# Mask rows and loads at the head, routed rows in the fill, and the last feed-forward rows: three seams of a four-layer kernel re-ordered

## What was changed

At the head the bulk loads of `X` and `CX` are issued ahead of the mask rows, the load of `CT` moves behind the first three stacks, the scaled bias is written by ScalarE, the mask parts are cast once and copied from there, zeros and ones come from GpSimd, and ScalarE's queue issues the mask rows; the norms of batches 4 to 7 move into the first steps. The eight routed rows are combined one by one among the windows -4 to 1, and the first two projections have banks of their own. The five last windows go: their work is written between the first steps of the third attention, and six of the eight fed rows are turned in the windows.

```diff
-
-            sp.wait_ge(a_one, 1)
-            sp.dma_start(SCR1, onerow).then_inc(a_exd, 16)
-            sp.wait_ge(a_exs, 12)
-            sp.dma_start(SCRE[:, 0], exq).then_inc(a_exd, 16)
-            sp.dma_start(SCRE[:, 1], exk).then_inc(a_exd, 16)
             sp.dma_start(X[:, 2:8, :], x_cbt[:, 2:8, :]).then_inc(ld_x, 16)
...
-            sp.dma_start(CT[:, :, 0:NT], ctxT.rearrange("(k p) n -> p k n", p=128)).then_inc(ld_c, 16)
-            sp.wait_ge(a_exd, 48)
+
+        def s0_extra(eng, n, half):
+
+            p, h0 = n % 3, 8 * half
+            for e, S in enumerate((QS, KS)):
+                eng.dma_start(S[p][72:90, h0:h0 + 8, :], SCRE[n, e].rearrange("r (a t) -> r a t", a=1)
+                              .broadcast_to([18, 8, D])).then_inc(a_stk[p][half], 16)
 
...
-            for e, S in enumerate((QS, KS)):
-                sp.dma_start(S[p][72:90, h0:h0 + 8, :], SCRE[n, e].rearrange("r (a t) -> r a t", a=1)
-                             .broadcast_to([18, 8, D])).then_inc(done, 16)
+            if n >= 3:
+                s0_extra(sp, n, half)
...
-            split_out(0)
-            for half in range(2):
-                s0_stack(sp, 0, half)
-            for p in range(3):
-                sp.dma_start(KS[p][90:93, :, :].rearrange("p h t -> p (h t)"), SCR1).then_inc(a_exd, 16)
-            sp.wait_ge(a_exd, 96)
-            for n in (1, 2):
+            for n in range(3):
                 split_out(n)
                 for half in range(2):
                     s0_stack(sp, n, half)
-                if n == 1:
-                    s1_sp0(sp)
+            s1_sp0(sp)
             for n in range(1, B):
...
 
         def s0_masks(dve):
 
-            dve.memset(onerow, 1.0)
-            dve.memset(exone, 1.0).then_inc(a_one, 1)
-            dve.memset(exk.rearrange("b r t -> b (r t)").bitcast(F32), 0.0).then_inc(a_exs, 1)
             dve.tensor_scalar(exr[:, 0], msk8, -NEG, None, ALU.mult).then_inc(a_exs, 1)
             dve.tensor_scalar(exr[:, 1], msk8, NEG, -NEG, ALU.mult, ALU.add).then_inc(a_exs, 1)
             dve.tensor_scalar(exr[:, 2], msk8, -1.0, 1.0, ALU.mult, ALU.add).then_inc(a_exs, 1)
-            dve.wait_ge(a_exs, 4)
             k9 = exk.rearrange("b (w i j) t -> b w i j t", w=2, i=3)
             q9 = exq.rearrange("b (w i j) t -> b w i j t", w=2, i=3)
-
-            def put(i):
-
+            for i in range(3):
+                dve.wait_ge(a_exs, 3 + 2 * i)
+                dve.tensor_copy(expart[:, i], exr[:, 0:3]).then_inc(a_exs, 1)
+                if i < 2:
+                    dve.wait_ge(a_exs, 4 + 2 * i)
+                    dve.tensor_tensor(exr[:, 0:3], exr[:, 0:3], expart[:, i], ALU.subtract).then_inc(a_exs, 1)
+            dve.wait_ge(a_exs, 8)
+            dve.wait_ge(a_one, 2)
+            for i in range(3):
                 for w in range(2):
-                    dve.tensor_copy(q9[:, w, i], exr[:, w:w + 1].broadcast_to([8, 3, D]))
-                t = dve.tensor_copy(k9[:, 0, :, i], exr[:, 2:3].broadcast_to([8, 3, D]))
-                t.then_inc(a_exs, 1)
-
-            def rest(i):
-                for w in range(2):
-                    dve.tensor_tensor(exr[:, w], exr[:, w], q9[:, w, i, 0], ALU.subtract)
-                dve.tensor_tensor(exr[:, 2], exr[:, 2], k9[:, 0, 0, i], ALU.subtract).then_inc(a_exs, 1)
-
-            put(0)
-            dve.wait_ge(a_exs, 5)
-            rest(0)
-            dve.wait_ge(a_exs, 6)
-            put(1)
-            dve.wait_ge(a_exs, 7)
-            rest(1)
-            dve.wait_ge(a_exs, 8)
-            put(2)
-            dve.wait_ge(a_one, 1)
-            for i in range(3):
-                dve.tensor_copy(k9[:, 1, i, 0], exone).then_inc(a_exs, 1)
+                    dve.tensor_copy(q9[:, w, i], expart[:, i, w:w + 1].broadcast_to([8, 3, D]))
+                dve.tensor_copy(k9[:, 0, :, i], expart[:, i, 2:3].broadcast_to([8, 3, D])).then_inc(a_exs, 1)
+
...
-            dve.wait_ge(a_ld, 96)
-            dve.tensor_scalar(bqs, bqk[:, 0:1], float(8.0 ** -0.5), None, ALU.mult).then_inc(a_tmq, 1)
...
+                if n < 2 and h in (5, 7):
+                    for u in range(2):
+                        b = 4 + 2 * n + u
+                        if h == 5:
+                            ln_stats(dve, b, u, b)
+                        else:
+                            ln_apply(dve, b, u, b)
...
+            act.wait_ge(a_ld, 96)
+            act.activation(bqs, bqk[:, 0:1], ACT.Copy, scale=float(8.0 ** -0.5)).then_inc(a_tmq, 1)
             queries_keys(0)
             queries_keys(1)
+            act.wait_ge(a_exs, 11)
+            act.dma_start(SCRE[:, 0], exq).then_inc(a_exd, 16)
+            act.dma_start(SCRE[:, 1], exk).then_inc(a_exd, 16)
+            act.wait_ge(a_exd, 32)
+            for n in range(3):
+                for half in range(2):
+                    s0_extra(act, n, half)
+            act.wait_ge(a_one, 3)
+            act.dma_start(SCR1, onerow).then_inc(a_exd, 16)
+            act.wait_ge(a_exd, 48)
+            for p in range(3):
+                act.dma_start(KS[p][90:93, :, :].rearrange("p h t -> p (h t)"), SCR1).then_inc(a_exd, 16)
...
             split(0)
-            for n in range(2, B):
+            pool.memset(onerow, 1.0).then_inc(a_one, 1)
+            for n in (2, 3):
                 ln_rsqrt(pool, n, n % 2)
             split(1)
             for n in range(B + 3):
+                if n < 2:
+                    for u in range(2):
+                        ln_rsqrt(pool, 4 + 2 * n + u, u)
...
-                             (low, rows(lower)), (upperf, b_upper), (b2w, b_b2)):
+                             (low, rows(lower)), (upperf, b_upper), (b2w, b_b2),
+                             (CT[:, :, 0:NT], ctxT.rearrange("(k p) n -> p k n", p=128))):
                 sp.dma_start(dst, src).then_inc(b_ld, 16)
...
-            for b in range(B):
-                signal, at = b_ga[b // 2]
-                dve.wait_ge(signal, at + 32)
-                dve.scalar_tensor_tensor(out=X[:, b, :], in0=G2[:, b, 0, :], scalar=wA[:, b:b + 1], in1=X[:, b, :],
-                                         op0=ALU.mult, op1=ALU.add).then_inc(b_acc, 1)
-                dve.wait_ge(b_acc, B + 2 * b + 1)
-                dve.scalar_tensor_tensor(out=X[:, b, :], in0=G2[:, b, 1, :], scalar=wB[:, b:b + 1], in1=X[:, b, :],
-                                         op0=ALU.mult, op1=ALU.add).then_inc(b_acc, 1)
-                call = LN_FIRST + B + b
-                ln_stats(dve, call, b % 2, b, (b_acc, B + 2 * b + 2))
-                if b > 0:
-                    ln_apply(dve, call - 1, (b - 1) % 2, b - 1)
-            ln_apply(dve, LN_FIRST + 2 * B - 1, (B - 1) % 2, B - 1)
+
+        def first_half(dve, b):
+            signal, at = b_ga[b // 2]
+            dve.wait_ge(signal, at + 32)
+            dve.scalar_tensor_tensor(out=X[:, b, :], in0=G2[:, b, 0, :], scalar=wA[:, b:b + 1], in1=X[:, b, :],
+                                     op0=ALU.mult, op1=ALU.add).then_inc(b_acc, 1)
+
+        def second_half(dve, b):
+            dve.wait_ge(b_acc, B + 2 * b + 1)
+            dve.scalar_tensor_tensor(out=X[:, b, :], in0=G2[:, b, 1, :], scalar=wB[:, b:b + 1], in1=X[:, b, :],
+                                     op0=ALU.mult, op1=ALU.add).then_inc(b_acc, 1)
+            ln_stats(dve, LN_FIRST + B + b, b % 2, b, (b_acc, B + 2 * b + 2))
+
+        def routed_row(dve, b):
+            second_half(dve, b)
+            if b + 1 < B:
+                first_half(dve, b + 1)
+            ln_apply(dve, LN_FIRST + B + b, b % 2, b)
...
-            for b in range(B):
-                ln_rsqrt(pool, LN_FIRST + B + b, b % 2)
...
         HALVES = 2 * B
-        WINDOWS = range(-4, 2 * B + 5)
+        WINDOWS = range(-4, 2 * B)
         ORDER = [("attend", 0), ("attend", 1)]
         for m in range(B):
             ORDER += [("attend", m + 2)] * (m + 2 < B) + [("feed", m)]
         LN23 = {what: i for i, what in enumerate(ORDER)}
+        FED = 6
+        TURNS23 = []
+        TURNED = {}
+        for k in range(B + 1):
+            TURNS23 += [("attend", k - 1)] * (0 <= k - 1 < B) + [("feed", k - 3)] * (0 <= k - 3 < FED)
+            TURNED[k] = 2 * B + len(TURNS23)
+        TB23 = {what: 2 * B + i + 1 for i, what in enumerate(TURNS23)}
+        FEED_BANK = [7] * FED + [6] * (B - FED)
 
...
+        QK_BANK, V_BANK = ([4 * (n == 1) + i for n in range(B)] for i in range(2))
+
         def s23_pe(pe):
-            def project(n):
-                pe.wait_ge(tb_ev, 2 * B)
-                if n > 0:
+            def project_context(n):
+                if n >= 2:
                     pe.wait_ge(c_qkT, n)
                     pe.wait_ge(c_v, n)
                 if n >= 4:
-                    pe.wait_ge(tb_ev, 2 * B + n - 3)
-                for src, w, dst in ((XNT, 0, P[:, 0, 0:D]), (CT, 1, P[:, 0, D:2 * D]), (CT, 2, P[:, 1, 0:D])):
+                    pe.wait_ge(tb_ev, TURNED[n - 3])
```

(226 more changed lines are left out.)

25 lines of the change are left out of this document (13 added, 12 removed).

## What the kernel has to compute

```python
x = x + L0_xattn(layernorm(x), ctx, mask, mask)    # heads of 8 over channels, 256 x 256 scores, additive mask -1e6
x = x + L0_ffn(layernorm(x))                       # 8 experts, each row routed to its top 2, GELU
x = x + L1_xattn(layernorm(x), ctx)                # 16 heads of 16, q and k RMS-normed, 128 x 128 scores
x = x + L1_ffn(layernorm(x))                       # 4-bit fake-quantised, 256 -> 1024 -> 256, ReLU
x = x + L2_xattn(layernorm(x), ctx)                # 16 heads of 128
x = x + L2_ffn(layernorm(x))                       # dense + top 2 of 8 LoRA experts
x = x + L3_xattn(layernorm(x), ctx, kvmask)
x = x + L3_ffn(layernorm(x))                       # a decoder block of its own, 8 experts
```

## Where the time went without the edit

| what | before |
|---|---|
| median of 3 runs | 1443.09 us |
| the profiled execution | 1441.15 us, span 1439.3 us, mean granted clock 0.949 |
| TensorE matmuls / VectorE / ScalarE / GpSimd, share of the span | 85% / 50% / 36% / 19% |
| chain that ended last | PE 62%, DVE 16%, ACT 8%, issue 7%, DMA 4% |
| matmul busy, granted clock: 0 to 20 us; 20 to 40 us | 2.04 us, 1.00; 2.04 us, 1.00 |
| first routed row: combine begins; its turned copy ends | 429.26 us; 434.40 us |
| 430 to 446 us; 446 to 460 us | 4.21 us, 0.50; 7.88 us, 0.62 |
| 580 to 590 us; 590 to 600 us; 600 to 614 us | 5.91 us, 0.84; 5.83 us, 0.50; 8.54 us, 0.58 |
| 640 to 700 us; 700 to 860 us | 57.62 us, 1.00; 160.00 us, 1.00 |

### One profiled run, no edit

The page is one execution under the profiler, slowest core; times in us unless marked ns, Lnnn a source line. Parts: engine busy times, 40 slices in busy tenths (PEclk is TensorE's granted clock), DMA queues, the critical chain, the costliest instruction groups (busy, mean ns, idle before and its releaser), DMA issues.

```text
span 1439.3 us, 20859 instructions
## 1 busy us (share of the span) xinstructions
PE 1218.5 (85%) x7342; PEld 887.2 (62%) x7342; DVE 722.2 (50%) x1688; ACT 514.7 (36%) x1774; POOL 271.7 (19%) x404
## 2 busy tenths in 40 slices
PE   1488885999975878599999999968788888799998
PEld 0255442899963655487888888745555555545555
DVE  6577745212225687634554545456565655432323
ACT  0055551333311566332333333334454455411100
POOL 2344311123212344300000000111222222100000
PEclk9999996999995999699999999989899999999999
DMA  3443306898855100010000000300100000000100
GB/s 110 138 127 111 97 13 239 289 328 326 325 177 201 48 1 1 1 41 1 1 1 1 1 1 30 117 1 1 31 1 0 1 1 1 0 2 29 30 27 33
DMA packets 54235, 103.88 MB, mean 72 GB/s; under 512 B 7692, under 2 KB 38428, under 8 KB 48220
## 3 DMA queue, kind: packets, MB, share of 16 engines
q1 hardware_dynamic: 50776, 96.37, 20.0%
q0 software_dynamic: 2208, 6.03, 1.2%
q10 hardware_dynamic: 1152, 0.20, 0.1%
HBM read 93.96 MB, written 8.43 MB: 71 GB/s over the span
## 4 chain that ended last, share of the span: by engine, by line
PE 62%; DVE 16%; ACT 8%; issue 7%; DMA 4%; POOL 2%; SPq 1%; ACTq 0%; DVEq 0%; POOLq 0%
PE P L2445 8%; PE P L801 6%; PE P L811 5%; PE P L1630 4%; PE P L1673 4%; PE P L1639 4%; PE P L1623 4%; PE P L2456 3%; ACT big L1998 3%; PE P L1815 2%; PE P L1764 2%; PE P L1770 2%; PE P L1648 2%; PE P L1663 2%; DVE small L465 2%
## 5 line engine op out<-in xcount | busy, mean ns | idle before, releaser
L2445 PE MATMUL P<-XNT,big 128*128 128x512 f32 x256 | 112.5, 593 | 0.4 <-DVE small L2492 0.4
L139 POOL TENSOR_TENSOR lrs<-lve,mhalf 128x1 f32<-128x1 f32 x64 | 37.1, 580 | 386.4 <-DVE lve L130 354.9
L465 DVE TENSOR_REDUCE small<-P 128x2 f32<-128x512 f32 x128 | 83.7, 682 | 47.2 <-PE P L297 46.3
L1909 ACT ACTIVATE big<-P,small 128x128 f32<-128x128 f32 x128 | 45.2, 366 | 153.1 <-DVE small L2074 153.1
L840 ACT ACTIVATE big<-P,big 128x128 f32<-128x128 f32 x184 | 52.5, 368 | 124.0 <-PE P L801 111.0
L513 ACT ACTIVATE big<-P 128x512 f32<-128x512 f32 x128 | 72.3, 597 | 60.5 <-PE P L310 56.2
L801 PE MATMUL P<-big 128*128 128x128 f32 x736 | 87.1, 277 | 0.1
L801 PEld LDWEIGHTS P<-big 128*128 128x128 f32 x736 | 85.3, 194 | 0.3 <-DMA big<-b_w 0.3
L297 PE MATMUL P<-big 90*128 90x256 bf16 x256 | 55.7, 309 | 33.0 <-DMA big<-scr_e 22.6
L811 PE MATMUL P<-big 128*128 128x256 f32 x368 | 83.1, 379 | 0.0
L2445 PEld LDWEIGHTS P<-XNT,big 128*128 128x128 f32 x256 | 48.5, 190 | 55.4 <-issue 54.0
(11 more groups left out here) (370 smaller groups left out, 2783.2 us busy)
## 6 DMA issues: line engine op xcount, KB each, us to landing
big<-b_w SPq DMA_DIRECT2D x23, 1028.0 KB
big<-b_w SPq DMA_DIRECT2D x23, 1024.0 KB
big<-scr_qk SPq DMA_DIRECT2D x96, 96.0 KB
scr_qk<-big SPq DMA_DIRECT2D x8, 384.0 KB
big<-scr_e SPq DMA_DIRECT2D x32, 72.0 KB
big<-d_w SPq DMA_DIRECT2D x2, 1024.0 KB, 9.6
big<-moe_y SPq DMA_DIRECT2D x8, 256.0 KB, 4.0
big<-e_wq SPq DMA_DIRECT2D x4, 512.0 KB, 5.8
```

What stands on the lines that cost most here:

```text
L465: dve.tensor_reduce(negM[:, h, :], P[:, h % 2, :].rearrange("p (c s) -> p c s", c=2), AX.X, ALU.max, negate=True).then_inc(a_max, 1)
L2445: m = pe.matmul(P[:, bank, :], w[u][:, k, 128 * c:128 * c + 128], XNT[:, k, 512 * (q % 2):512 * (q % 2) + 512], start=(k == 0), stop=(k == ...
```

## A guess before measuring

Three stretches were taken as bound by order and latency, not engine throughput: head 22, routed rows 12, last feed-forward rows 15, sum 49, so 1443 − 49 = 1394 us, 8 times in 10 between 1380 and 1412.

## On the chip

Run time went down by 3.7%.

The changed kernel takes 1387.72 us (median of 4 runs, 1383.81 to 1391.34) against 1440.65 us (1438.07 to 1444.08): a ratio of 0.9631, 95% interval 0.959 to 0.9672, or 53 us less. The forecast was 1394 us, between 1380 and 1412. The profiled execution took 1390.28 us, with a span of 1388.4 us and a mean granted clock of 0.958 (0.949 before).

A forecast was written before the change was run, and what follows sets the result against it.

The forecast's parts named there:

- the head: First batch: scaled bias from ScalarE starts splitting and scratch write about 17 us earlier; forecast gain 22 us.
- the drain: Last feed-forward rows, last weighing to first queries: 28 us pass, 10 of matmul time and 3 of waits remain; gain 15 us.
- the seams: Three stretches, at head, routed rows and last feed-forward rows, should shrink; stages between merely start earlier; 49 us in all.
- the routed rows: Combine to first projection and the fill behind: only row 0 needed first; forecast gain 12 us.
- the scratch write: Head: starts about 17 us earlier and, with bulk loads ahead of it, falls from 7.3 to about 3 us.
- The deferred norms: Head: VectorE's four deferred norms in the first batches give some of the gain back; no separate size.
- the earlier first projection: Routed rows: first projection needs only row 0, about 5 us after the combine starts; gain 15 us.
- banks of its own for batch 1: Fill after the routed rows: separate banks for batch 1 shorten it by perhaps 3 us.
- rows between the fill's steps: Fill: six rows of about 2 us of VectorE work, put between its steps, cost about 6 us.
- moved matmuls: Drain work moved into an attention with TensorE nearly full: matmul time remains, about 10 us at full clock.
- new waits: Drain work moved into the third attention: new waits in the in-order queues cost 3 us.
- The feared end: Second attention: routed rows thin the fill, clock stays at half, 49 us more, 1443 us; within 0.5% 0.03, slower 0.03.

## Looking back

### Why the prediction was right, and where its terms were off

The main cause of the 53 us is that three stretches in which TensorE waited on chains over other engines and transfers were filled or shortened; the largest is the drain of the second feed-forward, 28 us between the last weighing and the third attention's first queries, which is 0.2 us in the changed kernel. With the drain put back alone the kernel takes 1407.07 us and 26.8 us stand there again. That no stage between the seams would take the gains back held, up to shifts between profiles of one code: the combine began at 413.0 to 418.4 us in six profiles with the changed head. These shifts go with the granted clock. From the step at the head at which TensorE's matmuls become faster to the second router, 139.9 to 142.2 us pass at a mean clock of 0.99 in three of the six, and 144.4 to 146.0 at 0.95 to 0.96 in the other three (140.2 at 1.00 in the kernel before).

The forecast was 22 us from the head, 12 from the routed rows and 15 from the drain, 49 in all. Two of these were mis-sized, in opposite directions: the head fell short by some 5 us and the drain brought some 5 to 8 more. That the sum came within 4 us of the measured 53 is in part luck.

The head was worth about 16.6 us, not 22: the head's part alone brings 1439.65 down to 1423.02 us, with an interval of 9 to 19. The mechanism was the one forecast: the copy of the first queries no longer waits for a bias written behind the mask rows, and the scratch write starts 17.05 us earlier. What was mis-sized is the rest. The write was to fall from 7.3 to about 3 us with the bulk loads ahead of it, but fell to 4.78, and to 4.04 to 6.19 in other runs with this head. The loads' tail is still moving then, with the transfer engines busy for 0.67 of the time between 17 and 19.5 us, but no run shows what the write takes without it. The first scores then came 18.75 us earlier, so 0.8 was lost in the stack's reads. The last of them landed 5 us after its issue, and holding back eight of the other queue's twelve mask-row transfers changed the wait only from 8.97 to 8.64 us. Some 2 more were lost by the second router, whose input came 16.8 us earlier. Of these, 1.7 lie between the first scores and the step at which TensorE's matmuls become faster, 35.3 us after the change and 33.6 before. The deferred norms stand on the chain there, 1.66 us at one place, but no run takes them out, so that they are the cause is likely and not shown.

The routed rows were put at 12 us: 15 from the earlier first projection, 3 from banks of its own for batch 1, less 6 for rows between the fill's steps. By stretches it was 11.6 us (21.0 to the first scores, less 9.4 in the windows), so the net held, as far as windows that move by 4 us between profiles of one code can tell. Its parts did not quite: from the combine to the first scores it gained 5.5 us beyond the 15.5 of the projection, where 3 were forecast, and the rows and what else lengthens the windows took 9.4. With all eight rows ahead of the windows again the kernel took 1399.03 us, 11.3 more than the changed kernel, and its windows were 2.4 to 6.6 us shorter than in four profiles with the rows among them; 6 were forecast. What the rest of the 9.4 is stays open. Five of the fed rows' turns, not six, now lie in these windows, about 0.3 us each at the full clock; the sixth is done in the third attention.

The drain was put at 15 us: 28, less 10 for moved matmuls that an almost full TensorE must still do, less 3 for new waits. It was 20 to 23: with the drain put back the kernel took 19.4 us more by the medians and 21 by the ratios, the stretches of that run give 26.6 less 6.3, and those of the kernel before give 27.9 less 5.2. The matmuls that moved sum to 7.8 us at a clock of 1.00 (an output of 1.03, three downs of 1.04, four ups of 0.61, two turns of 0.60, of two rows each), and the waits did not come: the third attention had gaps of its own in its first steps, which took in 1.5 to 2.6 us of the work. In its first 70 us TensorE is busy for 68.8 us, against 66.8 before. The step that missed is thus the cost of the moved work, 13 forecast and 5.2 to 6.3 measured.

The feared end, the clock at half through the attention after the fill, did not come: 0.55 to 0.64 until 443 us, and 1.00 from 455.5 on. Nor was the half clock what made the drain long: with added matmuls that held it at 1.00 the kernel took 1407.18 us against 1407.07 without them, the drain took 27.4 us against 26.8, and one of its batches still took 7.53 us, of 8.72.

### What to carry to other kernels

A drain in which one engine idles between others' steps is worth most of its length, here 20 to 23 of 28 us, once its work is written between the steps of the next stage, even if that stage looks full: the moved work costs its time at the full clock, less the gaps that the stage has. Price a seam from both sides, by the stretch that shrinks and by the stretch that takes its work in; here the second took back 9.4 of 21 us and 5.2 of 27.9. Where runs of one code differ by 4 us in a stage, compare stretches between starts of the same line rather than whole times, and take each stretch from several profiles with its granted clock: here one stretch of the same code held to 0.4 us and another moved by 4.

### What the runs showed of the hardware

TensorE's granted clock stood at 0.50 (1.2 GHz) in two stretches of a drain where it was busy for 2.22 to 3.48 of 7 us, and at 1.00 (2.4 GHz) where added matmuls brought that to 6.46 and 6.70; the same eight matmuls took 1.89 and 1.05 us. At the start of the span the recorded clock does not show TensorE's rate: it reads 1.00 there in both kernels, while a pair of matmuls takes 0.61 us until 83 us before and 66 us after the change, and 0.38 behind that. Of six reads of 96 KB from DRAM into the stack, issued every 0.68 us, the last landed 5.03 to 5.81 us after its issue, whether a second queue issued 4 or 12 transfers beside them.
